# Loads of x and w_qk in smaller transfers, array warmed, queries evacuated in one operation, last output in halves

## What was changed

- x is loaded in three transfers (tile 0, tile 1, tiles 2 and 3) and normalised and transposed in the same units; each unit is evacuated by one operation where a half took two.
- w_qk is laid out anew and loaded in two transfers of 1 KB rows, one for each half of the output columns; a product waits for its half alone.
- The two biases come as full 128-row arrays instead of rows broadcast by the transfer.
- Twelve matmuls on the identity run before and between the first transposes, where there was one.
- A query bank is evacuated by one operation for both masked copies, where two were used.
- The focus weights and the causal mask are built at other places of the GpSimd order.
- The last output tile is computed, combined and stored in two halves of 128 columns.
- The orders of steps of all engines are written anew.

```diff
 PE_STEPS = """
-    warm0.0-29 hT0@0 hT1@1 qk0.1@2 qk0.3@3 qk0.0@4 qk0.2@5 max1.4@6|max1.6@7|max1.7@0|max1.5@2
-    max1.2@3|max1.0@1|max0.1@4|max0.3@5 qk1.2@6 qk1.0@7 qk1.3@0 max1.3@2|max0.2@6|max0.0@1 turn1.1@7 qk1.1@3 v1@0
-    max2.4@4|max2.11@5|max1.1@7|exp1.6@3 max2.14@6|max2.13@0|max2.15@1 turn0.0@2 turn1.0@3 v0@7
...
-    k1@1 proj3@6 yT2@4 r1@2 r0@7 w1@3 yT3@5 r2@1 k2@6 k3@4 r3@2 w2@5 w3@7"""
+    warm0.0-7 hT0@0 warm1.0-1 hT1@1 warm2.0-1 qk0.1@2 qk0.2@3 qk0.3@4 hT2@5 qk0.0@6
+    max1.7@7|max1.4@0|max1.5@1|max1.6@3 max0.1@4|max0.2@2|max0.3@5|max0.0@6 qk1.0@3 qk1.3@7 qk1.2@4 v0@3
+    max3.2@2|max1.3@7|max1.1@1|max1.0@4 max3.1@6|max2.3@0|max1.2@3 turn1.1@5 qk1.1@7 turn0.0@4 v1@5 turn1.0@1
...
+    attnT2@0 heads3.1 k1@3 proj2@6 attnT3@4 k0@1 proj3@2 w1@5 yT2@0 r0@7 r1@3 w0@6 yT3@4 k2@2 r2@0 k3@1 w2@4 r3@2
+    w3.1@3 w3@7"""
 ACT_STEPS = """
-    hT0 qk0.6-7 hT1 qk1.4-5 qk1.0-1 qk1.6-7 qk1.2-3 v1 exp1.6 v0 exp0.0 exp1.2 exp1.5 exp1.3 exp1.0-1 exp0.1-3
...
-    relu3 r3 sq3"""
+    hT0 hT1 qk0.6-7 hT2 qk1.0-1 qk1.6-7 qk1.4-5 v0 qk1.2-3 exp0.0 v1 exp1.0-1 exp0.2 exp0.1 exp0.3 exp1.3 exp1.5
...
+    r0 relu3 r2 sq3 r3"""
 DVE_STEPS = """
-    lnh0 lnh1 h0 h1 rows0 qk0.2-3 qk0.0-1 qk0.4-5 max1.4 max1.6-7 max1.5 max1.0 max1.2 max0.1 max0.3 add1.1 max0.2
...
-    diff0 mixr0 mixk0 mixr1 norm2 mixk1 norm3 lny2 y2 lny3 mixr2 y3 mixk2 diff3 mixk3 out1 out0 out2 out3"""
+    lnh0 lnh1 h0 h1 lnh2 h2 rows0 qk0.4-5 qk0.2-3 qk0.0-1 max1.6-7 max0.1-2 max1.5 max0.0 max1.4 max0.3 max1.3
...
+    add3.2 lny0 add3.3 lny1 y0 y1 norm2 diff1 mixk1 diff0 norm3 lny2 y2 lny3 diff2 y3 mixk2 diff3 mixk3 out1.0
+    out0.0 out2.0 out3.1 out3.0"""
 POOL_STEPS = """
-    rsh0 rsh1 v0 mask0.1 mask0.3 mask1.0 mask0.0 mask0.2 mask1.1-2 v1 mask1.3 xb0 mask2.0 rsy1 mask3.1 rsy0 mask3.0
-    mask2.1-3 mask3.2 xb1 mask3.3 rsy2 diff2 rsy3 mixr3"""
+    rsh0 rsh1 focus0 rsh2 causal0 xb0 v0 v1 xb1 mask0.1 mask0.0 mask1.0 mask1.3 mask0.3 mask1.1-2 mask0.2 mask2.0-2
+    mask3.0-1 mask2.3 rsy1 mask3.2 rsy0 mask3.3 mixk0 mixr0 rsy2 mixr1 rsy3 mixr2 mixr3"""
 
 
 def steps(text):
...
+    UNITS = [[0], [1], [2, 3]]
+    PIECES = [1] * (NT - 1) + [2]
...
-        wqk_sb = sb("wqk_sb", [P, NF, 2 * D])
+        wqk_sb = sb("wqk_sb", [P, NF, NF, SIDES, P])
...
-        columns_sb = sb("columns_sb", [P, NC + 2 * NF])
+        columns_sb = sb("columns_sb", [P, NC + 3 * NF])
         bias_columns = columns_sb[:, 0:NC].rearrange("p (s i e) -> p s i e", s=SIDES, i=NF)
-        mu_sb = columns_sb[:, NC:]
+        mu_sb = columns_sb[:, NC:NC + 2 * NF]
+        query_bias = columns_sb[:, NC + 2 * NF:]
...
+            for u, unit in enumerate(UNITS):
+                sp.dma_start(x_sb[:, unit[0]:unit[-1] + 1], x[tokens(unit)].rearrange("(n p) d -> p n d", p=P))\
+                    .then_inc(x_loaded[u], 16)
+            for i in reversed(range(NF)):
+                sp.dma_start(wqk_sb[:, i].rearrange("p n s q -> p n (s q)"), w_qk[i].rearrange("n p c -> p n c"))\
+                    .then_inc(wqk_loaded[i], 16)
             sp.dma_start(columns_sb[:], columns).then_inc(columns_loaded, 16)
             sp.dma_start(wv_sb[:], w_v).then_inc(wv_loaded, 16)
-            sp.dma_start(bv_sb[:], b_v[None, :].broadcast_to([P, D])).then_inc(bv_loaded, 16)
-            sp.dma_start(bproj_sb[:], b_proj[None, :].broadcast_to([P, D])).then_inc(bproj_loaded, 16)
+            sp.dma_start(bv_sb[:], b_v).then_inc(bv_loaded, 16)
+            sp.dma_start(bproj_sb[:], b_proj).then_inc(bproj_loaded, 16)
             sp.dma_start(wproj_sb[:], w_proj).then_inc(wproj_loaded, 16)
             sp.dma_start(wmix_sb[:], w_mix).then_inc(wmix_loaded, 16)
             for t in range(NT):
-                sp.wait_ge(out_ready, on_dve["out", t, 0])
-                sp.dma_start(out[tile(t)], out_sb[:, t]).then_inc(stored, 16)
-            sp.wait_ge(stored, 16 * NT)
+                for c in range(PIECES[t]):
+                    sp.wait_ge(out_ready, on_dve["out", t, c])
+                    sp.dma_start(out[tile(t), out_columns(t, c)], out_sb[:, t, out_columns(t, c)]).then_inc(stored, 16)
+            sp.wait_ge(stored, 16 * sum(PIECES))
...
                 if step == "warm":
-                    pe.matmul(psum[WARM][:, 0:P], ident[:], ident[:], start=True, stop=True)
+                    for _ in burst:
+                        pe.matmul(psum[WARM][:, 0:P], ident[:], ident[:], start=True, stop=True)
 
                 if step == "hT":
                     pe.wait_ge(h_ready, on_dve["h", t, 0])
                     bank_free(step, t, c)
+                    n = len(UNITS[t])
                     for i in range(NF):
-                        for a in range(TPH):
-                            mm = pe.transpose(bank_of("hT", t, 0)[:, i * HS + a * P:i * HS + (a + 1) * P],
-                                              h_sb[:, t * TPH + a, tile(i)], ident[:])
+                        for a, one_tile in enumerate(UNITS[t]):
+                            mm = pe.transpose(bank_of("hT", t, 0)[:, tile(i * n + a)], h_sb[:, one_tile, tile(i)], ident[:])
                     mm.then_inc(hT_ps, 1)
 
                 if step == "qk":
-                    pe.wait_ge(wqk_loaded, 16)
-                    bank_free(step, t, c)
-                    for i in range(NF):
-                        pe.wait_ge(hT_ready, NF * (on_act["hT", t, 0] - 1) + i + 1)
-                        mm = pe.matmul(bank_of(step, t, c)[:, 0:HS], wqk_sb[:, i, tile(c)], hT[:, i, half(t)],
-                                       start=(i == 0), stop=(i == NF - 1))
+                    side, i = c // NF, c % NF
+                    pe.wait_ge(wqk_loaded[i], 16)
+                    pe.wait_ge(hT_ready, on_act["hT", last_unit(t), 0])
...
                 if step == "w":
                     pe.wait_ge(k_act_ready, on_act["sq", t, 0])
                     bank_free(step, t, c)
+                    n = D // PIECES[t]
                     for i in range(NF):
-                        mm = pe.matmul(bank_of(step, t, c)[:, 0:D], k_act[:, t, i, :], wmix_sb[:, 2, i, :],
+                        mm = pe.matmul(bank_of(step, t, c)[:, 0:n], k_act[:, t, i, :], wmix_sb[:, 2, i, out_columns(t, c)],
                                        start=(i == 0), stop=(i == NF - 1))
                     mm.then_inc(w_ps, 1)
...
                 if step == "hT":
                     act.wait_ge(hT_ps, on_pe["hT", t, 0])
-                    for i in range(NF):
-                        act.activation(hT[:, i, half(t)], bank_of("hT", t, 0)[:, i * HS:(i + 1) * HS], ACT.Copy).then_inc(hT_ready, 1)
+                    act.activation(hT[:, :, tokens(UNITS[t])], bank_of("hT", t, 0)[:, 0:NF * len(UNITS[t]) * P]
+                                   .rearrange("p (i n) -> p i n", i=NF), ACT.Copy).then_inc(hT_ready, 1)
...
-                    variance(0, norms.index((step, t, c)) + 1, t * TPH, (t + 1) * TPH)
+                    variance(0, norms.index((step, t, c)) + 1, UNITS[t][0], UNITS[t][-1] + 1)
 
                 if step == "h":
                     dve.wait_ge(rstd_ready[0], on_pool["rsh", t, 0])
-                    for i in range(t * TPH, (t + 1) * TPH):
+                    for i in UNITS[t]:
                         last = normalised(0, i, h_sb)
                     last.then_inc(h_ready, 1)
 
@@ -586,13 +611,21 @@
                     side, i, e = c // (2 * NF), c // 2 % NF, c % 2
                     dve.wait_ge(qk_ps, on_pe["qk", t, c // 2])
                     dve.wait_ge(ones_ready, 1)
-                    dve.tensor_scalar(qk[:, side, i, e, half(t)], bank_of("qk", t, c // 2)[:, 0:HS], own[:, e:e + 1],
-                                      bias_columns[:, side, i, e:e + 1], ALU.mult, ALU.add).then_inc(qk_by_dve, 1)
+                    if side == 0:
+
+                        if e == 0:
+                            dve.scalar_tensor_tensor(
+                                qk[:, 0, i, :, half(t)], bank_of("qk", t, c // 2)[:, 0:HS].unsqueeze(1).broadcast_to([P, 2, HS]),
+                                query_bias[:, i:i + 1], own[:].unsqueeze(2).broadcast_to([P, 2, HS]),
+                                ALU.add, ALU.mult).then_inc(qk_by_dve, 2)
+                    else:
+                        dve.tensor_scalar(qk[:, side, i, e, half(t)], bank_of("qk", t, c // 2)[:, 0:HS], own[:, e:e + 1],
+                                          bias_columns[:, side, i, e:e + 1], ALU.mult, ALU.add).then_inc(qk_by_dve, 1)
...
                 if step == "out":
-                    dve.wait_ge(w_ps, on_pe["w", t, 0])
+                    dve.wait_ge(w_ps, on_pe["w", t, c])
                     dve.wait_ge(gate_ready, on_act["r", t, 0])
-                    dve.scalar_tensor_tensor(gated[:, t], gate[:, t], 1.0, bank_of("w", t, 0)[:, 0:D], ALU.add, ALU.mult)\
+                    place, n = out_columns(t, c), D // PIECES[t]
+                    dve.scalar_tensor_tensor(gated[:, t, place], gate[:, t, place], 1.0, bank_of("w", t, c)[:, 0:n], ALU.add, ALU.mult)\
```

(144 more changed lines are left out.)

8 lines of the change are left out of this document (removed).

## The computation

```python
x = x + attn(layernorm(x), c_attn_w, c_attn_b, c_proj_w, c_proj_b)
x = x + ffn(layernorm(x), W_r, W_k, W_v, mu_r, mu_k)
# attn: q, k, v = split(h @ c_attn_w + c_attn_b); causal softmax(q k^T / 4);
#       heads 0 to 2 weight one third of the keys by 1.6 and renormalise; @ v; @ c_proj_w + c_proj_b
# ffn:  prev = x shifted by one token; xr, xk = mix(x, prev, mu_r), mix(x, prev, mu_k)
#       sigmoid(xr @ W_r.T) * (relu(xk @ W_k.T) ** 2 @ W_v.T)
```

## Baseline

| what | before |
|---|---|
| median of 3 runs | 87.17 us (87.17 to 87.51) |
| the profiled execution, its own time | 86.91 us |
| its span, first to last instruction, slowest core | 85.1 us (cores 83.5 to 85.1) |
| mean granted TensorE clock by core | 0.993 to 1.000 |
| busy: PE, DVE, ACT, POOL | 74.4, 59.1, 38.6, 24.6 us |
| chain that ended last, by engine | PE 82%, DMA 9%, DVE 3% |

### One profiled run, no edit

The page is one execution under the profiler, slowest core; times in us unless marked ns, Lnnn a source line. Parts: engine busy times, 40 slices in busy tenths (PEclk is TensorE's granted clock), DMA queues, the critical chain, the costliest instruction groups (busy, mean ns, idle before and its releaser), DMA issues.

```text
span 85.1 us, 2631 instructions; the slowest of 8 cores (83.5 to 85.1 us)
## 1 busy us (share of the span) xinstructions
PE 74.4 (87%) x954; PEld 62.7 (74%) x954; DVE 59.1 (69%) x217; ACT 38.6 (45%) x83; POOL 24.6 (29%) x54
## 2 busy tenths in 40 slices
PE   2107799999999999999999999999999999996950
PEld 2006487677877799995878989889999879885830
DVE  3696044999495999889998754087079755879470
ACT  6002107007645068851007889999932353534400
POOL 6843000000000051079980000059496002505000
PEclk9999999999999999999999999999999999999997
DMA  0888386100000000000000000000000000000132
GB/s 11 253 166 200 85 211 256 55 4 0 8 0 0 0 0 8 0 0 4 8 4 0 12 0 0 8 0 0 8 0 8 0 0 0 0 8 0 39 117 93
DMA packets 2141, 3.32 MB, mean 39 GB/s; under 512 B 336, under 2 KB 1616, under 8 KB 2128
## 3 DMA queue, kind: packets, MB, share of 16 engines
q1 hardware_dynamic: 2128, 3.15, 13.6%
HBM read 2.63 MB, written 0.52 MB: 37 GB/s over the span
## 4 chain that ended last, share of the span: by engine, by line
PE 82%; DMA 9%; DVE 3%; issue 2%; SPq 1%; ACT 0%
PE psum L352 17%; PE psum L340 16%; PE psum L419 11%; PE psum L387 10%; DMA wqk_sb<-w_qk 9%; PE psum L443 4%; PE psum L477 4%; PE psum L397 4%; PE psum L460 3%; PE psum L407 3%; PE psum L469 3%; PE psum L428 2%; PE psum L435 2%; PE psum L451 1%; DVE mixed_in L639 1%
## 5 line engine op out<-in xcount | busy, mean ns | idle before, releaser
L602 DVE CUSTOM_DVE_ANT_0 masked_scores<-psum,causal 128x256 bf16<-128x256 f32 (+3 forms) x64 | 27.1, 486 | 2.3 <-PE psum L340 2.3
L508 ACT ACTIVATE probs<-psum 128x512 f32<-128x512 f32 x40 | 21.2, 610 | 4.1 <-PE psum L352 4.1
L340 PE MATMUL psum<-qk 32*128 32x256 f32 (+3 forms) x128 | 20.5, 451 | 0.1
L352 PE MATMUL psum<-qk 32*128 32x128 f32 x320 | 19.4, 280 | 0.0
L352 PEld LDWEIGHTS psum<-qk 32*128 32x128 f32 x320 | 18.0, 186 | 0.7 <-issue 0.5
L725 POOL TENSOR_SCALAR_AFFINE_SELECT probs<-probs 128x512 f32<-128x512 f32 x16 | 10.0, 654 | 16.8 <-ACT probs L508 16.8
L340 PEld LDWEIGHTS psum<-qk 32*128 32x128 f32 x128 | 11.0, 184 | 3.1 <-issue 1.9
L495 ACT ACTIVATE qk<-psum,columns_sb,own 128x256 f32<-128x256 f32 x10 | 4.9, 564 | 10.7 <-PE psum L387 10.7
L419 PE MATMUL psum<-probs,values 128*32 128x128 f32 x320 | 9.5, 274 | 0.0
L387 PE MATMUL psum<-hT,wqk_sb 128*128 128x256 f32 x32 | 9.1, 440 | 0.5 <-DMA wqk_sb<-w_qk 0.5
L708 POOL TENSOR_TENSOR values<-values,bv_sb 128x512 f32<-128x512 f32 x2 | 2.4, 1194 | 23.5 <-ACT values L500 23.5
(11 more groups left out here) (69 smaller groups left out, 88.7 us busy)
## 6 DMA issues: line engine op xcount, KB each, us to landing
wmix_sb<-w_mix SPq DMA_DIRECT2D x1, 768.0 KB, 11.9
x_sb<-x SPq DMA_DIRECT2D x2, 256.0 KB, 3.3
wqk_sb<-w_qk SPq DMA_DIRECT2D x1, 512.0 KB, 7.7
out<-out_sb SPq DMA_DIRECT2D x4, 128.0 KB, 1.7
wv_sb<-w_v SPq DMA_DIRECT2D x1, 256.0 KB, 8.6
wproj_sb<-w_proj SPq DMA_DIRECT2D x1, 256.0 KB, 10.6
bv_sb<-b_v SPq DMA_DIRECT2D x1, 128.0 KB, 8.4
bproj_sb<-b_proj SPq DMA_DIRECT2D x1, 128.0 KB, 10.3
```

Source lines behind the costliest of these rows:

```text
L340: return pe.matmul(ps[:, n * w:(n + 1) * w], qk_by_group[row_group(j), 0, g, tile(t)], qk_by_group[row_group(j), 1, g, 0:w], start=True, s ...
L352: return pe.matmul(ps[:, tile(n)], qk_by_group[row_group(j), 1, g, tile(kt)], qk_by_group[row_group(j), 0, g, tile(t)], start=True, stop=True)
L508: act.activation(probs[:, t % 2, first:first + S], bank_of(step, t, c)[:], ACT.Exp, scale=SCALE)\
L602: dve.tensor_tensor_reduce(masked_scores[:, done % 4, 0:w], bank_of(step, t, c)[:, e * w:(e + 1) * w], causal[:, S - w:S], -1.0, -NEVER, A ...
```

## Forecast, written ahead of the run

The prediction took the start as bound by w_qk's arrival, with the tensor engine busy nearly throughout afterwards. Start 2.4 us plus end 0.4 - 0.2 us gave 2.6 us, less a little for the new order: 84.7 us, range 83.3 to 86.2.

## On the chip

Faster: a run takes 3.3% less time than it did.

| what | before | after |
|---|---|---|
| median | 87.22 us (87.17 to 87.51, 4 runs) | 84.12 us (84.06 to 84.6, 4 runs) |
| ratio, 95% interval | | 0.9669 [0.9626, 0.9711] |
| span of the profiled execution, slowest core | 85.1 us | 82.9 us |
| span, mean of the 8 cores | 84.33 us | 81.74 us |

The change makes the kernel 3.1 us faster by the medians; 84.7 us was forecast. In some executions some cores run longer at a lower clock: the ratios leave these out and the medians do not, and two experiments (w_qk in one transfer, x in halves) have a trace of such an execution only, of which the first 16 us are read.

The account below looks back on a forecast made before the run.

Parts of the forecast that it names:

- The start is bound by the arrival of w_qk: Start: the query and key products wait for w_qk's one transfer, issued at 1.78 us and taking 7.71 us.
- an earlier w_qk: Start: the whole of w_qk lands at about 9.0 us, some 0.5 us earlier.
- The slow array: Start: 16 product instructions at 324 ns against 233 ns later; products on the identity during the transfers save 1.5 us.
- The sum at the start: Start: 0.5 earlier w_qk, 1.5 array speed, 0.9 first product, less 0.5 for transposes between products: 2.4 us.
- the first product did leave the wait for w_qk: Start: the first product is done by the time all of w_qk lands, gaining 0.9 us (4 x 233 ns).
- A little less for the new order: Whole kernel: the new order of steps takes a little, given no size, off the total gain of 2.6 us.
- The last output in halves: End: halving the two last vector operations saves about 0.4 us; two narrower products give back 0.2 us.

## Looking back

### Why the prediction was right, and where it was not

**Main cause.** The kernel got 3.1 us faster by the medians (87.22 to 84.12 us, ratio 0.9669). By the mean spans of the eight cores, which differ by 2.6 us, this is 1.8 us at the start, 1.0 us from the new order of steps behind it, and 0.2 us lost at the end. The 1.8 us needs two parts together: the array brought to its full pace by products on the identity, and x in tiles, so that the transposes follow before that pace is lost. With one product on the identity instead of twelve the first score came 1.9 us later and the kernel took 86.01 us; with x in halves the first score came 1.6 us later and the kernel took 1.1 us more by the ratios (0.9796 against 0.9669); and with products on the identity alone put into the kernel before it took 87.21 us against 87.35 us, which is no gain. The second transfer of w_qk adds 0.4 us at the first score. What the evacuation of the queries in one operation, the biases as full arrays and the moved building of weights and mask are worth was not measured.

**"The start is bound by the arrival of w_qk": wrong for most cores.** The page of the profile shows the slowest core, and there it was so: the products waited for the transfer until 9.49 us. On the other seven cores the chain of the same execution went through x, its layer norm and its transposes, which ended at 8.8 to 9.5 us; on core 0 the transposes (L378) and the products with w_qk (L387)

```profile
6.67 2.12 PE psum L378 x8
8.79 4.29 PE psum L387 x16
```

stand back to back. The forecast of 0.5 us for an earlier w_qk therefore took the wrong input as the more important: undoing the split of w_qk delayed the first score by 0.44 us, undoing the tiles of x by 1.59 us.

**The slow array, 1.5 us forecast: the mechanism right, the size near, the condition missed.** Instructions at the start took 324 ns where later ones took 233 ns, and the forecast multiplied the difference by 16. With the new orders and loads but one product on the identity, the first twelve took 454 ns each on the slowest core, and the kernel took 86.01 us, so the warm-up is worth 1.9 us there by the medians, 1.6 us by the ratios. But in the kernel before such products are worth nothing: TensorE then idles 1.25 to 2.4 us before its first transposes, seven of the eight cores were at the slow pace for their first products, and on five of them the granted clock fell to 0.50, the 1.2 GHz level, between 8 and 12 us. That the pause is the reason is the likely reading and not shown alone, since that kernel also has no products on the identity between its transposes, and the length of the pause does not sort the cores. In the changed kernel that pause is at most 0.62 us, the first products go at the full pace on seven of the eight cores, and the granted clock reads 1.00 on all eight from 2 to 16 us:

```profile
1.67 3.79 PE L394 MATMUL psum<-ident 128*128 128x128 f32 x16 [1.67 <-POOL ident L697]
5.91 0.54 PE L402 MATMUL psum<-ident,h_sb 128*128 128x128 f32 x2 [0.45 <-DVE h_sb L583]
6.28 0.61 PE L394 MATMUL psum<-ident 128*128 128x128 f32 x4
6.77 0.44 PE L402 MATMUL psum<-ident,h_sb 128*128 128x128 f32 x2
7.04 0.61 PE L394 MATMUL psum<-ident 128*128 128x128 f32 x4
7.77 2.96 PE L411 MATMUL psum<-hT,wqk_sb 128*128 128x256 f32 x12
```

This is core 2 after the change; L394 is the product on the identity, L402 the transpose, L411 the product with w_qk. The 16 first instructions on the identity go at 237 ns each; the 12 products with w_qk behind them go at 247 ns each with twice the columns, which is the full pace. On core 1, the slowest, the pause was the longest (0.62 us) and the pace was lost for a while: its 12 products took 3.50 us, 292 ns each. The Trainium skill, "TensorE: Matmul & The Clock Gate", section "What's actually happening", says that "the default state is throttled, and activity releases the throttle". The traces agree, with 454 against 249 ns for one form of instruction.

**The sum at the start, 2.4 us forecast, 1.8 us measured.** The terms were added as if one followed the other. They overlap: the first product did leave the wait for w_qk, 0.84 us sooner than with one transfer, but the products behind it waited for the second transfer on three of the eight cores (0, 3 and 5, until 8.4 to 9.2 us), and only 0.44 us of it reached the first score. The landing of the whole of w_qk, forecast 0.5 us earlier, moved from 8.71 to 8.57 us in the mean of the cores.

**"A little less for the new order": the wrong sign.** With the new orders alone the kernel took 86.4 us against 87.23 us, and the stretch from the first score to the last "k" product, 64.30 us before, took 63.15 us. The forecast had read the high busy share of TensorE (17.27 of 18.00 us late in the kernel) as no room. But a high busy share does not mean that nothing can go, as the profile counts a matmul as busy until its modelled end: with the same 915 TensorE instructions between the two marks on every core, its recorded idle time fell from 1.04 to 0.66 us in the mean, and the other 0.8 us of the gain lay in time that counts as busy. Which of the moved steps brings the gain was not isolated.

**The last output in halves, 0.2 us forecast: not shown.** The forecast took 0.4 us off the vector operations. Each became shorter, 0.29 instead of 0.42 us, but there are twice as many and they now wait for the gate of the scalar engine, so from the last "k" product to the end of the last of them it takes 3.73 us with halves and 3.78 us with the tile whole; and behind the last of them 2.61 us pass, where it was 2.15 us before and is 2.24 us with the tile whole. With the tile whole again the kernel took 84.8 us against 84.12 us, with an interval that overlaps that of the changed kernel.

The forecast of 84.7 us thus came near partly by luck, through errors that cancel in the mean spans: 0.6 us too much at the start and 0.4 us too much at the end, against at least 1.0 us too little in the middle. The 0.6 us between 84.7 and the measured 84.12 us is of the size by which the medians differ more than the spans of the profiled executions.

### What to carry to other kernels

Read the chain on every core before a wait is called the bound: here the slowest core waited for the weights and the seven others for x. Products that warm the array paid here only where real work followed them closely; look at the idle time between them and the first real product, and at the duration of one form of instruction against its duration late in the kernel. A new order of steps can be tried alone in the old kernel, and the marks of a few steps then tell its part from that of the loads.

### What the runs showed of the hardware that was not expected

- The granted clock in the records reads 1.00 at the start while instructions go at half pace: with one product on the identity twelve products took 454 ns each in stretches with a recorded clock of 1.00. The Trainium skill, "TensorE: Matmul & The Clock Gate", section "Seeing it yourself", warns that such records have been seen to be unreliable; the trace agrees, and the duration of one form is the better witness.
- The answer to a pause differed from core to core in one execution: with eight products on the identity in the kernel before, core 2 (idle for 1.35 us behind them) kept the fast pace, core 7 (1.56 us) fell to a clock of 0.50, and core 5, with the shortest pause (1.25 us), ran its transposes at the slow pace under a recorded clock of 1.00.
- With the last tile stored in two halves 2.61 us passed from the end of the last vector operation to the end of the span, with one store of the whole tile 2.15 to 2.24 us, though each of the two moved half the bytes.
